# Recurrent stage: order of the last block's products, of the recurrence steps and of the output products

## The diff under test

In the input phase of the last block the x product of chunk j + 1 goes ahead of the z product of chunk j, on TensorE and on ScalarE. The recurrence steps of half 0 are counted by one counter, and two steps in a row are made in some places of blocks 5 to 7. The state projection of the last block goes to px[0] and is issued after `direct(0)`, which waits for seven states instead of eight. `outputs(g)` runs chunk by chunk with all four banks (tiles) open, waits for one gated chunk at a time, and has `direct(g + 1)` ahead of its last chunk. VectorE gates each chunk of block 0 straight after its direct terms.

```diff
+        def last_inputs(g):
+            x_product(pe, g, 0)
+            for j in range(ECH):
+                if j + 1 < ECH:
+                    x_product(pe, g, j + 1)
+                z_product(pe, g, j)
+                if j == 1:
+                    state_inputs(g - 1, up)
...
         def direct(g):
             pe.wait_ge(S["h_ready"], (g // HB + 1) * SEQ)
-            pe.wait_ge(S["u_ready"], NB)
+            pe.wait_ge(S["u_ready"], NB - 1)
+            pe.wait_ge(S["lo_ready"], NB * CH)
...
         def outputs(g):
-            pe.wait_ge(S["gated"], (g + 1) * ECH)
             if g == 0:
+                pe.wait_ge(S["u_ready"], NB)
                 pe.wait_ge(S["conv_start"], NB * ECH)
                 pe.wait_ge(S["sig_ready"], NB * ECH)
-            for t in range(TPB):
-                wait(pe, S["x_ready"], (g - 1) * TPB + t + 1)
-                for j in range(ECH):
+            for j in range(ECH):
+                if j == ECH - 1 and g + 1 < NB:
+                    direct(g + 1)
+                pe.wait_ge(S["gated"], g * ECH + j + 1)
+                for t in range(TPB):
+                    if j == 0:
+                        wait(pe, S["x_ready"], (g - 1) * TPB + t + 1)
                     last = nc.tensor.matmul(op[t][:, 0:DM], conv[g][:, j, t * P:(t + 1) * P],
                                             c["w_out"][:, j, :], start=j == 0, stop=j == ECH - 1)
-                last.then_inc(S["op_ready"], 1)
+                    if j == ECH - 1:
+                        last.then_inc(S["op_ready"], 1)
 
         pe.wait_ge(rest_in, 8 * 16)
-        for g in range(NB):
+        for g in range(NB - 1):
             inputs(g)
-        state_inputs(NB - 1)
+        last_inputs(NB - 1)
         pe.wait_ge(at["x_ready"], NT)
         direct(0)
+        state_inputs(NB - 1, up_last)
         for g in range(NB):
-            if g + 1 < NB:
-                direct(g + 1)
             outputs(g)
...
# ScalarE, after the gate of chunk j of block g
-                recur(0, first + j * 2 + 1)
+                steps(g, 2 if g > HB and j % 2 == 1 else 1)
...
+        def last_inputs(g):
+            x_part(g, 0)
+            steps(g, 1)
+            for j in range(ECH):
+                if j + 1 < ECH:
+                    x_part(g, j + 1)
+                    steps(g, 2)
+                gate(g, j)
+                if j == 1:
+                    state_inputs(g - 1, up)
+                steps(g, 1)
...
+        done = [-5]
+
+        def steps(g, n):
+            for _ in range(n if g >= HB else 0):
+                recur(0, done[0])
+                done[0] += 1
...
# VectorE
         def gated_block(g):
             for j in range(ECH):
                 direct(g, j)
-                if g < HB and j > 0:
+                if g == 0:
+                    gated(g, j)
+                elif g < HB and j > 0:
                     gated(g, j - 1)
-            if g < HB:
+            if 0 < g < HB:
                 gated(g, ECH - 1)
```

More of the change, by code:

```diff
@@ L914, in recurrent @@
     yp = m.ps("yp", (P, TPB, 512))
-    tp, up = [yp[:, i, :] for i in range(CH)], yp[:, 2, 0:P]
+    tp, up, up_last = [yp[:, i, :] for i in range(CH)], yp[:, 2, 0:P], px[0][:, 0:P]
     op = px + pz
@@ L994, in inputs, with state_inputs @@
                     z_product(pe, g, j)
-                if j == 1 and g + 1 < NB:
+                if j == 1:
                     transposes(g + 1)
                 if j == 2 and g > 0:
-                    state_inputs(g - 1)
-        def state_inputs(g):
+                    state_inputs(g - 1, up)
[7 more added lines that the diff above has]
+                    state_inputs(g - 1, up)
+        def state_inputs(g, bank):
             pe.wait_ge(S["conv_ready"], g * ECH + ECH)
             wait(pe, S["u_ready"], g)
+            if g == NB - 1:
+                pe.wait_ge(S["conv_start"], NB * ECH)
             for j in range(ECH):
                 for q in range(TPB):
-                    last = nc.tensor.matmul(up[32 * q:32 * q + 32, :], c["A"][:, j, :],
+                    last = nc.tensor.matmul(bank[32 * q:32 * q + 32, :], c["A"][:, j, :],
                                             conv[g][:, j, q * P:(q + 1) * P], start=j == 0,
@@ L1064, in program_act @@
         high = lambda n: act_high(act, n)
-        def inputs(g, first):
-            for j in range(ECH):
[L1068 to L1086, removed]
@@ new lines, in x_part @@
+        def x_part(g, j):
+            act.wait_ge(S["proj_ready"], g * ECH + j + 1)
+            wait(act, S["conv_ready"], g * ECH + j - 1)
+            nc.scalar.activation(xpad[j % 2][:, :, TAPS - 1:TAPS - 1 + SEQ],
+                                 px[j % 2][:, :].rearrange("p (b s) -> p b s", s=SEQ), ACT.Identity,
+                                 bias=cv[:, j:j + 1]).then_inc(S["x_part"], 1)
+            if g == 0 and j == 0:
+                act.wait_ge(S["tap_bias_ready"], 2)
+            nc.scalar.activation(conv_of(g, j), px[j % 2][:, :], ACT.Identity, bias=tap_bias[:, j:j + 1],
+                                 scale=cv[:, 12 + j * TAPS + TAPS - 1:12 + j * TAPS + TAPS]
+                                 ).then_inc(S["conv_start"], 1)
@@ new lines, in gate, with inputs @@
+        def gate(g, j):
+            act.wait_ge(S["z_ready"], g * ECH + j + 1)
+            if g == NB - 1 and j < 2:
+                act.wait_ge(S["tp_ready"], NB)
+            if g == NB - 1 and j == 3:
+                act.wait_ge(S["conv_ready"], g * ECH + 3)
+            nc.scalar.activation(gate_of(g, j), pz[j % 2][:, :], ACT.Sigmoid,
+                                 bias=cv[:, ECH + j:ECH + j + 1]).then_inc(S["sig_ready"], 1)
+        def inputs(g):
+            for j in range(ECH):
+                x_part(g, j)
+                steps(g, 1)
+                gate(g, j)
+                if j == 1:
@@ L1087, in inputs @@
                     high(g + 1)
                 if j == 2 and g > 0:
-                    state_inputs(g - 1)
-                recur(0, first + j * 2 + 1)
-        def state_inputs(g):
-            act.wait_ge(S["up_ready"], g + 1)
-            nc.scalar.activation(state[:, g, :], up, ACT.Copy).then_inc(S["u_ready"], 1)
+                    state_inputs(g - 1, up)
+                steps(g, 2 if g > HB and j % 2 == 1 else 1)
[6 more added lines that the diff above has]
+                    steps(g, 2)
+                gate(g, j)
+                if j == 1:
+                    state_inputs(g - 1, up)
+                steps(g, 1)
@@ L1096, in recur, with state_inputs @@
+        def state_inputs(g, bank):
+            act.wait_ge(S["up_ready"], g + 1)
+            nc.scalar.activation(state[:, g, :], bank, ACT.Copy).then_inc(S["u_ready"], 1)
+        done = [-5]
[3 more added lines that the diff above has]
+                done[0] += 1
         def recur(half, s):
@@ L1109, in program_act @@
         act.wait_ge(S["w_low"], 2 * CH)
-        for g in range(NB):
+        for g in range(NB - 1):
             if g == 1:
                 deviation(act, 1)
[L1113 to L1116, removed]
+            inputs(g)
+        last_inputs(NB - 1)
+        while done[0] < SEQ:
+            steps(NB - 1, 1)
+        state_inputs(NB - 1, up_last)
         for s in range(SEQ):
```

## The computation

```python
x_proj, z = split(layernorm(x) @ W_in + b_in)          # 512 + 512 channels
xc = depthwise_conv(x_proj, conv_w) + conv_b           # 4 taps, causal along the sequence
def step(h, xt):                                       # 32 steps, 16 states
    h = tanh(xt @ A + h)
    return h, h @ C.T + Dp * xt
y = sigmoid(z) * ys
x = x + y @ W_out + b_out
```

## Baseline

| what | value |
|---|---|
| median of 3 runs | 1584.17 us |
| profiled execution, own time | 1580.36 us |
| its span | 1578.6 us |
| PE, DVE, ACT, POOL busy | 96%, 70%, 52%, 46% |
| mean granted TensorE clock | 0.989 |
| granted clock, 875 to 885, 885 to 895, 895 to 905 us | 0.94, 0.55, 1.00 |
| PE busy in the same three stretches of 10 us | 6.33, 5.88, 10.00 us |

### Its profile

The page is one execution under the profiler, slowest core; times in us unless marked ns, Lnnn a source line. Parts: engine busy times, 40 slices in busy tenths (PEclk is TensorE's granted clock), DMA queues, the critical chain, the costliest instruction groups (busy, mean ns, idle before and its releaser), DMA issues. The chain is left out here.

```text
span 1578.6 us, 46520 instructions
## 1 busy us (share of the span) xinstructions
PE 1521.1 (96%) x15440; PEld 1317.3 (83%) x15440; DVE 1104.9 (70%) x3822; ACT 822.6 (52%) x2012; POOL 732.6 (46%) x733
## 2 busy tenths in 40 slices
PE   6899999999999999999899897979999999999998
PEld 5688888888888888888777686858888888888887
DVE  6477777777777777778898783597565555655565
ACT  4676766667676666677577405622333333333332
POOL 2376666666666666666312362242332323333232
PEclk9999999999999999999999898999999999999999
DMA  5411212211111121111000001000000000000003
GB/s 178 123 57 44 57 43 56 56 43 57 44 56 56 43 57 45 54 55 32 3 1 1 1 1 31 11 11 11 11 20 10 10 10 10 10 20 10 0 0 106
DMA packets 38998, 57.03 MB, mean 36 GB/s; under 512 B 5728, under 2 KB 20064, under 8 KB 38944
## 3 DMA queue, kind: packets, MB, share of 16 engines
q1 hardware_dynamic: 37136, 54.88, 12.0%
q10 hardware_dynamic: 1808, 1.45, 0.3%
HBM read 50.02 MB, written 6.29 MB: 36 GB/s over the span
## 5 line engine op out<-in xcount | busy, mean ns | idle before, releaser
L1586 POOL TENSOR_TENSOR ex_h_lo<-ex_h,ex_h_hi 128x512 fp32r<-128x512 f32 x128 | 168.8, 1319 | 379.9 <-ACT ex_h_hi L1518 379.9
L634 ACT ACTIVATE at_prob<-at_prob,at_least 128x257 f32<-128x257 f32 x512 | 256.9, 503 | 154.1 <-DVE at_least L744 154.1
L680 POOL TENSOR_TENSOR at_prob<-at_prob,at_inv 128x514 f32<-128x514 f32 x256 | 264.8, 1045 | 103.7 <-DVE at_inv L752 94.3
L1652 DVE SCALAR_TENSOR_TENSOR g_x_tok<-ex_yp,e_weight,g_x_tok 128x256 f32 (+1 forms) x512 | 212.6, 477 | 104.5 <-PE ex_yp L82 104.3
L674 POOL TENSOR_TENSOR c_ctx_lo<-c_ctx_raw,c_ctx_hi 128x1028 fp32r<-128x1028 f32 x63 | 150.9, 2396 | 129.7 <-ACT c_ctx_hi L626 129.7
L744 DVE CUSTOM_DVE_ANT_0 at_prob<-at_sc,c_mask_add 128x257 f32<-128x257 f32 x512 | 199.0, 423 | 0.0
L1518 ACT ACTIVATE ex_h_hi<-ex_h 128x512 fp32r<-128x512 f32 x128 | 80.9, 632 | 188.5 <-DVE ex_h L1645 188.5
L80 PE MATMUL at_pj<-c_wh,c_ctx_hi 128*128 128x256 f32 x512 | 162.9, 318 | 0.0
L80 PE MATMUL ex_yp<-ex_w_hi,ex_h_hi 128*128 128x256 f32 x544 | 154.2, 284 | 3.6 <-issue 2.7
L82 PE MATMUL ex_yp<-ex_w_lo,ex_h_hi 128*128 128x256 f32 x544 | 153.9, 283 | 0.0
L81 PE MATMUL ex_yp<-ex_w_hi,ex_h_lo 128*128 128x256 f32 x544 | 153.9, 283 | 0.0
(11 more groups left out here) (263 smaller groups left out, 3926.0 us busy)
## 6 DMA issues: line engine op xcount, KB each, us to landing
c_ctx_raw<-in_ctxT SPq DMA_DIRECT2D x64, 514.0 KB, 4.0
e_w_raw<-in_w_exp SPq DMA_DIRECT2D x17, 384.0 KB, 3.1
g_x_tok<-in_x SPq DMA_DIRECT2D x8, 512.0 KB, 10.8
out<-g_x_tok SPq DMA_DIRECT2D x8, 512.0 KB, 2.9
vw<-f_vw_sb SPq DMA_DIRECT2D x32, 64.0 KB, 1.7
at_vw<-vw SPq DMA_DIRECT2D x128, 16.0 KB, 1.6
r_conv<-in_W_in SPq DMA_DIRECT2D x2, 512.0 KB, 4.7
r_w_out<-in_W_out SPq DMA_DIRECT2D x1, 512.0 KB, 4.5
```

The source lines that it names most:

```text
L634: nc.scalar.activation(prob[:, b, g, :], prob[:, b, g, :], ACT.Exp, bias=least[b][:, g:g + 1], scale=-1.0, accum_out=total[b][:, g:g + 1]) ...
L680: nc.gpsimd.tensor_tensor(prob[:, b, 2 * h:2 * h + 2, :], prob[:, b, 2 * h:2 * h + 2, :], inv[b][:, 2 * h:2 * h + 2].unsqueeze(2).to_broad ...
L1586: nc.gpsimd.tensor_tensor(h_lo[slot][:, :], h[ipar][:, :], h_hi[slot][:, :].bitcast(F32), ALU.subtract).then_inc(S["h_lo_ready"], 1)
L1652: last = nc.vector.scalar_tensor_tensor(out=xt, in0=yp[ipar][:, t, :], scalar=c["weight"][:, bass.ds(ti, 1), bass.ds(e, 1)].rearrange("p a ...
```

## Timing with the edit

Slower: a run takes 1.6% more time than it did.

| | before | after |
|---|---|---|
| median | 1583.57 us (1581.6 to 1584.25, 4 runs) | 1609.24 us (1605.48 to 1610.79, 4 runs) |
| ratio to before | | 1.0157, 95% interval 1.0141 to 1.0173 |
| span of the profiled execution | 1578.6 us | 1603.6 us |
| PE, DVE, ACT, POOL busy in it | 96, 70, 52, 46% | 95, 69, 51, 46% |
| from the start of the last matmul of the last z product to the first output product | 13.2 us | 3.3 us |

The timeline of TensorE after the change, from the direct terms of block 0 into block 2, answers to the earlier trace rows. For one matmul instruction of the direct and the output products the trace holds two records, and it is these records that the rows count: a row with x4 is one chunk's product for two tiles, a row with x2 for one tile. px and pz are the four output banks, two each.

A forecast was written before the change was run, and what follows sets the result against it. Bound: the way into the outputs, then TensorE. First product 10.5 us earlier, but three rounds of 13.8 and three of 11.4 us end at 978 against 957, 21 slower, plus 1 us clock in three: 1608 us, range 1599 to 1619.

The forecast's parts named there:

- That the new output order costs the time: Output phase: VectorE empties banks only after the next block's direct and gated terms; 978 against 957 us before, 21 us slower.
- Which half of the order: Output blocks: late direct terms, 5.05 us on VectorE, then four banks at 1.0 us each, all needed by the first chunk.
- The rounds: Output phase: three blocks of 13.8 us, then three of 11.4 us where GpSimd gates and VectorE needs 2.69 us, not 5.05.
- the clock: TensorE in the long output rounds: 3.8 us idle may lower its clock, 1 us more in each of the three.
- The front part: Way into the outputs: last convolution ends about 1.7 us earlier, first product starts near 881, 10.5 us earlier.
- The other outcome, about 1575 us: Output phase: if banks came free without stopping TensorE, most of 10.5 us would stay; faster by over 0.2%: chance 0.05.

## Afterwards

### Why the prediction of 1608 us held, and which of its steps missed

The change made the kernel slower by 1.57% (1609.24 against 1583.57 us; ratio 1.0141 to 1.0173), and 1608 us, range 1599 to 1619, had been forecast. The main cause is where TensorE issues the direct terms (h @ C.T) of the next block: behind three of the four chunks of the current one. With nothing but these terms moved ahead of the first chunk, for blocks 1 to 6, and the chunk order over four open banks kept, the kernel took 1582.93 us, the time of before (1582.94).

- **That the new output order costs the time.** Right. In the output phase TensorE makes a block's products from chunks that VectorE has combined and gated, into four banks that VectorE then empties. It was forecast that VectorE would work on the next block only after TensorE had nearly finished the current one, and would empty the four banks after that. In the trace VectorE takes up block 1 at 886.93, empties the first bank at 891.97, and TensorE, done at 888.8, stands for 3.76 us; in all its products wait 19.6 us for such adds. The new output order alone, put into the kernel before, cost 35.4 us. In the first long round VectorE for its part stood idle for 6.06 us until the next direct terms came. The Trainium skill, page "PSUM — Partial Sum Buffer", section "Engine vs sequencer instructions", says that VectorE's queue is strict FIFO. By that rule the finished banks must wait behind the gating of block 1, which stands ahead of the adds in VectorE's program, and the trace agrees: they lie finished from 888.8 to 891.97. The other order on VectorE, the adds first, was not run.
- **Which half of the order.** The forecast chained both: late direct terms, and a first chunk that needs all four banks. The runs tell them apart. Late terms with the old order, one tile and bank after another, took 1615.88 us, early terms with the old order 1579.78 us: 36 us between them. Four open banks cost about 3 us where the terms are early (1582.93 against 1579.78) and save 6.6 us where they are late (1609.24 against 1615.88), because in blocks 4 to 7 a block then starts on its first gated chunk, where the tile order waits 4.0 us for GpSimd to gate all four. Of those 3 us about 1.8 lie at the end: the last block's four tiles finish together, VectorE trails behind them, and the next phase's first matmul stands for 7.71 us instead of 5.95.
- **The rounds.** A round runs from the direct terms of one block to those of the next. Three of 13.8 us and three of 11.4 us, with 1 us more in each long one for a slower clock, were forecast; 15.2, 14.4, 14.1 and 12.6, 11.4, 12.6 us were measured, 80.3 us in all against 78.6. The mis-sized term is the clock: it was charged to the long rounds alone, at 3 us in all, and put at nothing in the short ones. In the trace the first products after the 3.76 us take 1.9 to 2.2 us for four matmuls instead of 1.03, the lower of the clock's two levels (1.2 and 2.4 GHz), and two of the three short rounds are slow as well: 12.6 us where the one between them, at a granted clock of 1.00, takes 11.4. Beyond the 75.6 us forecast without any clock term that is 4.7 us: 2.3 in the long rounds, less than the 3 forecast, and 2.4 in the short ones. The Trainium skill, page "TensorE: Matmul & The Clock Gate", section "What's actually happening", says that the throttled state is the default and that activity releases it. By that rule a gap in TensorE's work can cost more than its own length, as the products behind it may run at the lower clock, and the trace agrees: 2.12 us for four matmuls behind the 3.76 us, 1.03 us later on.
- **The front part.** A first product 10.5 us earlier was forecast; counted from the last z product it comes 9.9 us earlier (3.3 us behind it instead of 13.2). Its steps held: the last convolution chunk starts 2.65 us earlier in the trace, of which 1.25 us is that everything up to the last z product ran that much earlier in this execution, so 1.4 us against the 1.7 forecast, and the direct terms of block 0 follow the last z product at once. This gain was in the sum, and it is why the whole change costs 25.7 us and not 35.4.
- **The other outcome, about 1575 us.** This step missed. It said that most of the 10.5 us by which the first product was to start earlier would stay if the banks stopped nobody. With the direct terms early and the old tile order in blocks 1 to 7, only 3.2 us stayed (1579.78 against 1582.94). TensorE can start early but then meets VectorE, which in the trace of before needs 9.0 us for each of blocks 2 and 3 against TensorE's 8.2, and later GpSimd: it waits 3.7 us where it had not waited before, 2.6 of them for VectorE and 1.1 for GpSimd. In the trace of before TensorE, which started late, had no such wait from 891.54 on. So removing the loss in blocks 1 to 7 did not bring the forecast gain. What is open is block 0: it kept its late direct terms in that run, and its share in the 2.22 us wait that follows it was not measured.

### What to carry to other kernels

Where two engines work in a pipeline, the short product that feeds the other engine's next block belongs ahead of the long products of the current one; put behind three quarters of it in six blocks, it cost 26 us here, though TensorE did the same work. A wait that starts work on finer pieces (one gated chunk instead of four) saved 6.6 us here where the direct terms came late and TensorE stood waiting for gated chunks; where they came in time, the order that goes with it cost 3 us instead. An earlier start is worth only what the next slowest engine lets through: a first product 9.9 us earlier made the kernel 3.2 us faster.

### What the runs showed of the hardware

In the changed kernel TensorE meets the same waits at the start of each of blocks 4 to 7, one of 1.35 us and then short ones of 0.2 to 0.3 us. In blocks 4 and 6 the clock fell behind them, in blocks 5 and 7 it did not. Blocks 4 and 5:

```profile
933.79 0.67 PE L1046 MATMUL rec_px<-r_w_out,rec_conv 128*128 128x256 f32 x2 [1.35 <-DVE g_x_tok L1292]
934.69 0.70 PE L1046 MATMUL rec_px<-r_w_out,rec_conv 128*128 128x256 f32 x2 [0.23 <-DVE g_x_tok L1292]
935.69 2.21 PE L1046 MATMUL rec_pz<-r_w_out,rec_conv 128*128 128x256 f32 x4 [0.30 <-DVE g_x_tok L1292]
...
946.43 0.67 PE L1046 MATMUL rec_px<-r_w_out,rec_conv 128*128 128x256 f32 x2 [1.35 <-DVE g_x_tok L1292]
947.33 0.70 PE L1046 MATMUL rec_px<-r_w_out,rec_conv 128*128 128x256 f32 x2 [0.23 <-DVE g_x_tok L1292]
948.32 0.70 PE L1046 MATMUL rec_pz<-r_w_out,rec_conv 128*128 128x256 f32 x2 [0.30 <-DVE g_x_tok L1292]
```

The granted clock was 0.83 in the stretches 935 to 945 and 955 to 965 us and 1.00 in 945 to 955 us. The difference was 1.2 us in a round of 11.4. What decides between the two was not tried.

Interleaving the accumulation over four open banks, matmul by matmul, costs TensorE nothing by itself: at the full clock sixteen matmuls take 3.45 us from start to start (881.28 to 884.73), and as long in the kernel before (948.96 to 952.41), where a bank is finished before the next is opened.
